# Attention heads of a small audio tower: queries and keys packed without padding, biases inside the products

### What is the reference?

```python
E, H, D = 192, 12, 16                       # width, heads, head size; N = 128 tokens
h = _ln(x, ln1_g, ln1_b)
qkv = h @ in_w.T + in_b
q, k, v = jnp.split(qkv, 3, axis=-1)        # each reshaped to (B, N, H, D)
scores = jnp.einsum('bqhd,bkhd->bhqk', q, k) / jnp.sqrt(jnp.float32(D))
attn = jax.nn.softmax(scores, axis=-1)
ctx = jnp.einsum('bhqk,bkhd->bqhd', attn, v).reshape(B, N, E)
x = x + ctx @ out_w.T + out_b
```

### Which lines change?

Queries and keys are multiplied together as three blocks of 128 columns without padding, in bank 7. Two heads share 32 partitions; the keys of each head stand in a copy of their own in which the other head's rows are multiplied by zero (`odd` holds the two masks). The context of two heads is accumulated into the same 32 partitions from values with zero columns, so it needs two blocks rather than three, and the projection two products. Biases of queries, keys and values become a row of the weights against a row of ones. The scores take 4, 4, 2 and 2 heads in banks 0 to 3 in place of 3 each. The weights are loaded by 25 transfers that stand ahead of the first FFN piece of stage B.

```diff
@@ -260,8 +260,8 @@
         A = dict(lt0=lt0, lt1=lt1, x0=x0, x1=x1, wpw=wpw, fd=fd, fs=fs, cv0=cv0, cv1=cv1, hp=hp, hT=hT, Z=Z, yn=yn, st=st, mv=mv, rs=rs)
         scope.pop().close()
 
-        Cm = dict(wq=sb("wqC", [128, 2, 384]), wk=sb("wkC", [128, 2, 384]), wv=sb("wvC", [128, 2, C]),
-                  wo=sb("woC", [128, 3, C]), **normed_rows("C", 6))
+        Cm = dict(wqk=sb("wqkC", [128, 2, 384]), wv=sb("wvC", [128, 2, C]), wo=sb("woC", [128, 2, C]),
+                  odd=sb("odd", [128, 2]), **normed_rows("C", 6))
         mem = ExitStack()
         scope.append(mem)
         Bm.update({n: [sb(f"{n}B{i}", sh) for i in range(2)] for n, sh in (
@@ -275,8 +275,20 @@
         Cm.update(E=[sb(f"E{i}", [128, HEADS, T]) for i in range(2)], PT=sb("PT", [128, HEADS, T]),
                   **{n: [sb(f"{n}C{i}", sh) for i in range(2)] for n, sh in (
                       ("zT", [128, 2, T]),
-                      ("qT", [128, 3, T]), ("kT", [128, 3, T]), ("v", [128, HEADS, 32]), ("mx", [128, HEADS]),
-                      ("nm", [128, HEADS]), ("sum", [128, HEADS]), ("rd", [128, HEADS]), ("cT", [128, 3, T]))})
+                      ("qT", [128, 2, T]), ("kT", [128, 4, T]), ("v", [128, HEADS // 2, 4, HD]), ("mx", [128, HEADS]),
+                      ("nm", [128, HEADS]), ("sum", [128, HEADS]), ("rd", [128, HEADS]), ("cT", [128, 2, T]))})
+
+        def head_row(h):
+
+            return 32 * (h // 2 % 4), h // 8
+
+        def head_place(h):
+
+            return h // 2 % 4, h % 2 + 2 * (h // 8)
+
+        def head_index(h):
+            j, g = head_place(h)
+            return (0, 4, 8, 10)[j] + g
         scope.pop().close()
         scope.pop().close()
 
@@ -407,14 +419,32 @@
             w_ffn = d["w_ffn"].rearrange("p (f n) -> p f n", f=NF)
             sp.dma_start(WD2[:, :, :], w_ffn[:, :, 2 * HID:WEACH]).then_inc(s["in_D"], 16)
 
+            for n, first, rest in (("wqC", 0, 128), ("wkC", 256, 192)):
+                of = d[n].rearrange("p k (h x) -> p k h x", x=32)[:, :, :, 0:HD]
+                bias = d["cols"].rearrange("(j x) n -> n j x", x=32)[QB if n == "wqC" else KB:(QB if n == "wqC" else KB) + 3, :, 0:HD]
+                for h0, h1, at in ((0, 8, first), (8, HEADS, rest)):
+                    w = Cm["wqk"][:, :, at:at + HD * (h1 - h0)]
+                    for k in range(2):
+                        for r in ((slice(0, 128),) if k == 0 else (slice(0, 64), slice(65, 128))):
+                            sp.dma_start(w[r, k, :].rearrange("p (h x) -> p h x", x=HD), of[r, k, h0:h1, :])\
+                                .then_inc(s["in_C"], 16)
+                    for g in range(h0 // 4, h1 // 4):
+                        sp.dma_start(w[64:65, 1, HD * (4 * g - h0):HD * (4 * g + 4 - h0)].rearrange("p (h x) -> p h x", x=HD),
+                                     bias[g:g + 1], allow_slow_non_contiguous=True).then_inc(s["in_C"], 16)
+            sp.dma_start(Cm["wv"][:, 0, :], d["wvC"][:, 0, :]).then_inc(s["in_C"], 16)
+            for r in (slice(0, 64), slice(65, 128)):
+                sp.dma_start(Cm["wv"][r, 1, :], d["wvC"][r, 1, :]).then_inc(s["in_C"], 16)
+            sp.dma_start(Cm["wv"][64:65, 1, :], d["rows"][0:1, ROW["in_bv"][0]:ROW["in_bv"][1]]).then_inc(s["in_C"], 16)
+            for g in range(3):
+                sp.dma_start(Cm["wo"][64 * (g % 2):64 * (g % 2) + 64, g // 2, :],
+                             d["woC"].rearrange("(j x) g n -> g j x n", x=32)[g, :, 0:HD, :]).then_inc(s["in_C"], 16)
+
             def load_piece(u):
 
                 after(sp, "w_lo", u, back=2)
                 sp.dma_start(raw[u.slot][:, :, :], w_ffn[:, :, bass.ts(u.v, PIECE)]).then_inc(s[f"in_w{u.slot}"], 16)
 
             pipelined(sp, B, 2, 2, [(load_piece, 0)])
-            for n in ("wq", "wk", "wv", "wo"):
-                load(Cm[n][:, :, :], n + "C", "in_C")
             ended(2)
             pipelined(sp, B, 2, 2, [(lambda u: load_piece(shifted(u)), 0)])
             ended(3)
@@ -542,7 +572,7 @@
 
             def c_turn(u):
                 after(pe, "c_normed", u)
-                after(pe, "c_q", u, back=1)
+                after(pe, "c_zT", u, back=1)
                 after(pe, "c_added", u, back=4)
                 pe.transpose(PS[:, 6, 0:128], c["zn"][u.slot][:, 0:128], ident[:, :])
                 pe.transpose(PS[:, 6, 128:256], c["zn"][u.slot][:, 128:256], ident[:, :]).then_inc(s["c_turned"], 1)
@@ -554,25 +584,17 @@
 
             c = Cm
 
-            def c_queries(u):
+            def c_queries_keys(u):
                 z = c["zT"][u.slot]
                 after(pe, "c_zT", u)
-                for g in range(3):
-                    o, k = PS[:, 6, g * T:(g + 1) * T], slice(g * 128, (g + 1) * 128)
-                    mm(o, c["wq"][:, 0, k], z[:, 0, :], True, False)
-                    last = mm(o, c["wq"][:, 1, k], z[:, 1, :], False, True)
-                last.then_inc(s["c_q_made"], 1)
-
-            def c_keys(u):
-                z = c["zT"][u.slot]
-                after(pe, "c_zT", u)
-                after(pe, "c_k", u, back=1)
+                after(pe, "c_q", u, back=1)
+                after(pe, "c_k", u, back=1, per=2)
                 after(pe, "c_cT", u, back=3)
-                for g in range(3):
-                    o, k = PS[:, 7, g * T:(g + 1) * T], slice(g * 128, (g + 1) * 128)
-                    mm(o, c["wk"][:, 0, k], z[:, 0, :], True, False)
-                    last = mm(o, c["wk"][:, 1, k], z[:, 1, :], False, True)
-                last.then_inc(s["c_k_made"], 1)
+                for m in range(3):
+                    o, k = PS[:, 7, m * T:(m + 1) * T], slice(m * 128, (m + 1) * 128)
+                    mm(o, c["wqk"][:, 0, k], z[:, 0, :], True, False)
+                    last = mm(o, c["wqk"][:, 1, k], z[:, 1, :], False, True)
+                last.then_inc(s["c_qk_made"], 1)
 
             def c_values(u):
                 z = c["zT"][u.slot]
@@ -583,12 +605,12 @@
 
             def c_scores(u):
                 after(pe, "c_q", u)
-                after(pe, "c_k", u)
+                after(pe, "c_k", u, per=2)
                 after(pe, "c_exp", u, back=1)
-                for g in range(3):
-                    for j in range(4):
-                        last = mm(PS[:, j, g * T:(g + 1) * T], c["qT"][u.slot][32 * j:32 * j + HD, g, :],
-                                  c["kT"][u.slot][32 * j:32 * j + HD, g, :], True, True)
+                for h in (0, 2, 4, 6, 1, 3, 5, 7, 8, 10, 9, 11):
+                    (r, k), (j, g) = head_row(h), head_place(h)
+                    last = mm(PS[:, j, g * T:(g + 1) * T], c["qT"][u.slot][r:r + 32, k, :],
+                              c["kT"][u.slot][r:r + 32, 2 * k + h % 2, :], True, True)
                 last.then_inc(s["c_scored"], 1)
 
             def turn_weights(u, r):
@@ -615,12 +637,13 @@
                 after(pe, "c_v", u)
                 after(pe, "c_cT", u, back=1)
                 if later(u, 2):
-                    after(pe, "c_k", later(u, 2))
-                for h in range(HEADS):
-                    j, g = h % 4, h // 4
-
-                    last = mm(PS[32 * j:32 * j + 32, 7, g * T:(g + 1) * T], c["v"][u.slot][:, h, :],
-                              c["PT"][:, j * 3 + g, :], True, True)
+                    after(pe, "c_q", later(u, 2))
+                    after(pe, "c_k", later(u, 2), per=2)
+                for h in (0, 2, 4, 6, 1, 3, 5, 7, 8, 10, 9, 11):
+                    r, k = head_row(h)
+
+                    last = mm(PS[r:r + 32, 7, k * T:(k + 1) * T], c["v"][u.slot][:, h // 2, 2 * (h % 2):2 * (h % 2) + 2, :],
+                              c["PT"][:, head_index(h), :], h % 2 == 0, h % 2 == 1)
                 last.then_inc(s["c_attended"], 1)
 
             def c_project(u):
@@ -628,15 +651,15 @@
                 after(pe, "c_cT", u)
                 after(pe, "c_added", u, back=1)
                 if later(u, 3):
-                    after(pe, "c_q", later(u, 3))
-                for g in range(3):
-                    last = mm(PS[:, 6, 0:C], t[:, g, :], c["wo"][:, g, :], g == 0, g == 2)
-                last.then_inc(s["c_projected"], 1)
-
-            pe.wait_ge(s["in_C"], 64)
+                    after(pe, "c_zT", later(u, 3))
+                mm(PS[:, 6, 0:C], t[:, 0, :], c["wo"][:, 0, :], True, False)
+                mm(PS[:, 6, 0:C], t[0:C1, 1, :], c["wo"][0:C1, 1, :], False, True).then_inc(s["c_projected"], 1)
+
+            pe.wait_ge(s["in_C"], 16 * 25)
             pe.wait_ge(s["padded"], 17)
-            pipelined(pe, B, 2, 3, [(c_scores, 2), (from_second(c_turn), 1), (c_turn_p01, 3), (c_queries, 1), (c_turn_p2, 3),
-                                    (c_keys, 1), (c_values, 2), (c_project, 4), (c_attend, 3)])
+            pe.wait_ge(s["c_zeros"], 6)
+            pipelined(pe, B, 2, 3, [(c_scores, 2), (from_second(c_turn), 1), (c_turn_p01, 3), (c_queries_keys, 1),
+                                    (c_turn_p2, 3), (c_values, 2), (c_project, 4), (c_attend, 3)])
```

(53 more changed lines are left out.)

### What does the profiler show before the change?

How to read it: one execution, slowest core, us unless ns; L and a number is a source line. 1 busy time by engine, 2 the same in 40 slices (tenths; PEclk the granted TensorE clock), 3 DMA queues, 4 the chain that set the end, 5 groups by cost and what they waited for, 6 DMA issues and landing times. The chain is left out here.

```text
span 841.6 us, 13363 instructions
## 1 busy us (share of the span) xinstructions
PE 678.8 (81%) x4346; PEld 577.1 (69%) x4346; DVE 500.9 (60%) x1195; ACT 392.4 (47%) x1041; POOL 213.2 (25%) x390
## 2 busy tenths in 40 slices
PE   0889579888888896999999999999899989561433
PEld 0666478777877785899989989878777877440311
DVE  5798346658777772233481358554965487458552
ACT  2453156556776674443332263438234653352132
POOL 1388534345544442154200100100001000101010
PEclk9999889979999998999999999999999999785555
DMA  8000321210000000300000000000000000000000
GB/s 284 0 1 2 118 61 38 80 23 14 19 13 12 12 7 10 99 1 1 2 1 1 0 1 1 1 2 1 0 1 19 1 1 1 19 0 0 0 20 19
DMA packets 29861, 18.62 MB, mean 22 GB/s; under 512 B 23408, under 2 KB 27760, under 8 KB 29424
## 3 DMA queue, kind: packets, MB, share of 16 engines
q1 hardware_dynamic: 29808, 17.95, 7.5%
HBM read 16.37 MB, written 1.57 MB: 21 GB/s over the span
## 5 line engine op out<-in xcount | busy, mean ns | idle before, releaser
L449 PE MATMUL PS<-WD,G 128*128 128x192 f32 x960 | 173.7, 336 | 9.0 <-ACT G L973 9.0
L449 PEld LDWEIGHTS PS<-WD,G 128*128 128x128 f32 x960 | 162.5, 196 | 12.8 <-ACT G L973 10.2
L449 PE MATMUL PS<-X,WU 128*128 128x512 f32 x600 | 151.3, 409 | 7.4 <-DVE H L1138 4.0
L973 ACT ACTIVATE G<-PS,cols 128x512 f32<-128x512 f32 x120 | 82.8, 690 | 132.5 <-PE PS L449 132.5
L449 PEld LDWEIGHTS PS<-X,WU 128*128 128x128 f32 x600 | 114.4, 193 | 35.7 <-issue 7.9
L1940 POOL TENSOR_SCALAR rsF<-rsF 128x1 f32<-128x1 f32 x16 | 5.0, 311 | 251.6 <-ACT q2F L1083 251.6
L944 ACT ACTIVATE E<-PS,nmC 128x128 f32<-128x128 f32 x192 | 67.2, 385 | 1.2 <-DVE nmC L1337 1.1
L1138 DVE SCALAR_TENSOR_TENSOR thF<-thF,PS 128x512 f32<-128x512 f32 x16 | 11.0, 687 | 82.6 <-ACT thF L1076 82.6
L1791 POOL TENSOR_TENSOR WU<-raw,WU 128x240 f32 (+1 forms) x32 | 36.9, 1154 | 87.2 <-ACT WU L852 87.2
L1138 DVE SCALAR_TENSOR_TENSOR cv<-x,cols,cv 128x512 f32<-128x512 f32 x80 | 45.6, 644 | 4.9 <-ACT cv L862 4.9
L449 PE MATMUL PS<-cv,wpw 128*128 128x256 f32 x128 | 30.6, 395 | 20.8 <-POOL cv L1827 20.8
(11 more groups left out here) (259 smaller groups left out, 1405.3 us busy)
## 6 DMA issues: line engine op xcount, KB each, us to landing
raw<-in_w_ffn SPq DMA_DIRECT2D x32, 120.0 KB, 2.6
WD<-in_w_ffn SPq DMA_DIRECT2D x1, 2880.0 KB, 10.2
x<-in_x0b SPq DMA_DIRECT2D x1, 1572.0 KB, 8.2
out<-H SPq DMA_DIRECT2D x4, 384.0 KB, 2.6
rows<-in_rows SPq DMA_DIRECT2D x1, 1314.0 KB, 10.6
MIX<-in_w_in SPq DMA_DIRECT2D x1, 1024.0 KB, 4.8
x<-in_x1b SPq DMA_DIRECT2D x1, 786.0 KB, 10.1
x<-in_x0a SPq DMA_DIRECT2D x1, 524.0 KB, 3.4
```

Source lines behind the costliest of these rows:

```text
L449: return nc.tensor.matmul(o, l, r, start=start, stop=stop, **kw)
L973: act.activation(q["G"][:, m, :], up_bank(m), ACT.Gelu, bias=cols[:, HB + w * HCH + m:HB + w * HCH + m + 1]).then_inc(s["gelu"], 1)
```

### What were the times without the change?

| | before |
|---|---|
| median of 3 executions | 843.36 us (843.05 to 844.95) |
| profiled execution | 843.38 us, span 841.6 us |
| mean granted TensorE clock | 0.912 |
| PE, weight loads | 678.8 us (81%), 577.1 us (69%) |
| DVE, ScalarE, GpSimd | 500.9 us (60%), 392.4 us (47%), 213.2 us (25%) |
| DMA packets | 29861, of them 23408 under 512 B |

### What happened to the run time?

Run time went up by 3.0%.

| | before | changed |
|---|---|---|
| median | 843.4 us (843.05 to 844.95) | 871.14 us (860.16 to 872.43, 4 executions) |
| ratio | 1 | 1.0297, 95% interval 1.0211 to 1.0382 |
| profiled execution, span | 843.38 us, 841.6 us | 870.16 us, 868.4 us |
| mean granted TensorE clock | 0.912 | 0.875 |

A forecast was written before the change was run, and what follows sets the result against it. The prediction took a loop through DVE, not TensorE, to set the heads' stage's rate, and the loads to decide the total: 843.4 + 12 (loads) - 2 (heads' stage) = 853 us, range 843 to 864.

The forecast's parts named there:

- 12 us lost at the loads: Start of stage B: 25 weight transfers queued ahead of the first FFN piece lengthen ScalarE's stall by 5 to 14 us, 12 taken.
- 2 us won in the heads' stage: Heads' stage, sixteen batches: 0.62 us wait gone, DVE's extra reads mostly pay it back; 0 to 0.3 us less per batch.
- DVE's wait of 1.23 us for the queries: Heads' stage, each batch: the wait stays, as queries and keys come from six products, as many as the queries alone had.
- The 0.62 us wait for the keys: Heads' stage, each batch: DVE's second wait goes, since queries and keys come from one group of six products.
- DVE's reads: Heads' stage, each batch: three reads of 256 columns at 0.42 us each, 1.27 us, in place of two, 1.12 us.
- The backlog of small packets: Weight loads ahead of the first FFN piece: thousands of 64-byte packets, the reason to take 12 us from 5 to 14.
- The way to a faster time: Issues hide behind the large load, heads' stage gains a microsecond a batch, less some 5 us shift: 832 us; faster 0.14.

### Why was the prediction wrong?

The prediction said 853 us (843 to 864), 12 us lost at the loads and 2 us won in the heads' stage; measured were 871.14 us against 843.4. The direction was right, the size was not, and the step that failed is the one on the heads' stage: it said that DVE's wait of 1.23 us for the queries stays, and put what seven products fewer per batch do to TensorE's clock at nothing. The wait was 2.52 us, because the clock fell.

**The main cause of the miss: TensorE's clock in the heads' stage.** The prediction took all its terms there from rows with the clock at 1.00, and treated the seven products taken from TensorE as harmless, since TensorE did not set the rate. The mean granted clock of that stage fell from 0.96 to 0.84, and in the stretch that multiplies queries and keys, which DVE waits for, it read 0.56. Those six products took 2.68 us where they take 1.58 us at the full clock. DVE's wait for them grew from 1.23 to 2.52 us, and fifteen batches took 149.6 us in place of 138.3, a loss of 11.3 us where 2 us of gain were forecast. Six useless products added per batch, with everything else of the change kept, brought the clock back to 0.96, the fifteen batches to 139.7 us and the kernel to 858.9 us. And six products left out of the old kernel, with nothing else of the change, took its clock in this stage from 0.96 to 0.87; that kernel took 841.14 us, so the fall alone isn't yet a loss, as the left-out products also shortened the waits. The old kernel's own trace held the warning: in one batch the clock fell at the same place, the queries' products took 2.93 us, DVE waited 2.56 us for them and the next maximum came 10.6 us after the last, against 8.9 to 9.6 us around it.

The Trainium skill, in "TensorE: Matmul & The Clock Gate", section "Part 1: The HAM clock gate", says that "the default state is throttled, and activity releases the throttle"; by that the traces agree, 0.96 with the extra products and 0.84 without. Its section "HAM oscillation" tells of a kernel whose clock falls in every round, in the wait for a DMA between two groups of products; here the clock falls behind a pause of 1.8 us, in which DVE scales the weights and TensorE is silent, and recovers within the same batch.

The length of the pause doesn't decide. The old kernel kept 1.00 behind pauses of 1.51 us and lost it once behind one of 1.52 us, and with six products left out it lost the clock behind 1.38 us; the changed kernel with its weight transfers spread out held it behind 1.16 us and lost it behind 1.07 us. So less work is enough to bring the clock down. Whether the added products bring it back by their amount or by filling the pause was not separated, as they do both; nor is it shown why, in one execution with nothing changed, the clock holds in some batches and falls in the next.

**The heads' stage at the full clock** was read rightly. The 0.62 us wait for the keys vanished and DVE's reads paid it back: 0.42 us for the queries, 0.87 us for the two masked reads of the keys (1.27 us forecast for the three, 1.29 measured, 1.12 before). Where the clock held, DVE waited 1.15 us for the queries and batches took 8.8 us, against 8.9 to 9.6 us in the kernel before where its clock read 1.00. With the transfers spread out and the useless products added, the kernel took 844.04 us, ratio 1.0009 (0.9987 to 1.003), with batches of 9.0 to 9.1 us at the full clock. The useless products thus cost some 0.2 us a batch; that the new structure without them, at the full clock throughout, would gain a few microseconds is an estimate from 8.8 and 8.9 us a batch, and no run shows it.

**The loads.** The prediction said that 25 issues ahead of the first piece of the FFN weights would stall stage B by 5 to 14 us more, and took 12. This step held: ScalarE's cast of that piece started at 121.55 us in place of 107.89, 13.7 us later, near the upper end. The range came from issues of 0.46 to 0.87 us; they took 0.87 us each on average, the first five 1.6 to 2.2 us each while the 2880 KB load was in flight and the other twenty 0.6 us each. The backlog of small packets, which made the prediction take more than the middle, played no part behind the last issue: the cast began 2.7 us after the piece's issue, and pieces take 2.6 us to land at other times. With the transfers spread behind the pieces, two after each, the first cast came back to 107.34 us with no idle time more than before (10.23 us), and the kernel took 850.36 us. That is 20.8 us less than changed, more than the 14 us of the stall; in the traced execution 4.8 us of it are stage C's, which ran three of its batches at 8.8 us each with the clock high, before it fell into 10.0 to 10.6 us a batch.

**The way to a faster time** that the prediction named, issues hidden behind the large load and a microsecond a batch won in the heads' stage, did not come about: twenty of the 25 issues came behind that load, one after the other, and of the two waits only the 0.62 us one went, while the other doubled.

Of the 26.8 us by which the traced span grew, then, 13.7 us are the late first piece and 11.3 us the clock in the heads' stage; the rest, about 2 us, lies in small differences of the other stages.

### What carries over to other kernels?

Work taken from TensorE can cost time when TensorE is busy only in part: look at the granted clock around every stretch that others wait for, and price that stretch at both clock levels before forecasting a gain. Look for the few batches in the trace that are longer than the rest: here they showed the price. Count the DMA issues that stand ahead of the first transfer somebody waits for, here 0.6 us each, and 1.6 to 2.2 us each beside a large load; 25 of them held the next transfer back by 21 us, and spread between later transfers they held back nothing visible. A change in two places should be judged as two changes: here both lost time, one as a side effect of the fewer products, the other by the way in which the packed weights were loaded.

### What did the runs show of the hardware?

- The same twelve matmul passes of 128x128 fp32 took 1.58 us at full clock and 2.68 us with the clock mostly at the lower level, and one kernel went from 8.8 to 10.3 us a batch in mid-stage with the instructions unchanged.
- Added matmuls made a kernel faster: 871.14 to 858.9 us with 96 products more, and 850.36 to 844.04 us with the transfers spread in both.
- An issue on the sync engine's queue took 1.6 to 2.2 us while the 2880 KB load was in flight and the DMA engines were 94% busy, and 0.25 to 0.7 us after it. With the 25 transfers spread, one of them took 4.9 us beside that load, while two of the FFN pieces just ahead of it took 0.66 us each. The DMA engines were busy only 33% of 110 to 120 us, so there the issues and not the bytes took the time.
